# Logit columns sent through a DRAM scratch and read back as broadcast lines, in a four-layer graph network

### What does this kernel compute?

```python
def _gat_heads(x, adj, W, a):            # layer 1: 4 heads of 256, then once more with one head of 256
    Wh = jnp.einsum('bnf,hfo->bhno', x, W)
    f1 = jnp.einsum('bhno,ho->bhn', Wh, a[:, :O])      # own logit of a node
    f2 = jnp.einsum('bhno,ho->bhn', Wh, a[:, O:])      # its logit as a neighbour
    e = f1[:, :, :, None] + f2[:, :, None, :]
    e = jnp.where(e > 0, e, LEAKY_ALPHA * e)
    e = jnp.where(adj[None, None] > 0, e, NEG_INF)
    attn = jax.nn.softmax(e, axis=-1)
    return jnp.einsum('bhnm,bhmo->bhno', attn, Wh)
...
scores = jnp.einsum('bhqd,bhkd->bhqk', q, k) * scale    # layer 2: 8 heads of 32
attn = jax.nn.softmax(jnp.where(mask, -jnp.inf, scores), axis=-1)
out = jnp.einsum('bhqk,bhkd->bhqd', attn, v)
...
e = att_self + jnp.swapaxes(att_neigh, 1, 2)            # layer 4: one head of 128
alpha = jax.nn.softmax(jax.nn.leaky_relu(e, ALPHA) + NEG * (1.0 - adj), axis=-1)
```

### Which lines change?

No transposes, picks or outer sums are left for the logits and the reciprocals. The column is stored to a DRAM scratch by one DMA transfer and read back by another as a line that is the same in every partition (for F, the same in 32 partitions of a head). SP gets a list of its own for these transfers and for the loads and stores of the stream.

In layer 1 the eight logits of a node (four own, four as neighbour) become eight more columns of the head weights: 1032 columns, in three products of 344 in place of two of 512 and the product of the logits. ScalarE's leaky relu reads the line of one head from SBUF with the own logit as its bias, one instruction for each head, where it was one of 512 columns in PSUM. The copies to SBUF are three of a graph, and their tile has three slots in place of two. In chains C and E the leaky relu reads the line in place of PSUM, and what follows it works in SBUF. All lists are new.

```diff
 PE_ORDER = """
-B_oh.0:2 A_wh_hi.0:1 E_zT:6 C_pT:3 A_wh_lo.1:1 B_wh0.0:2 E_m.0:6 F_pTa.0:5 F_pTb.0:5 C_o:3 B_wh1.0:2 B_wh2.0:2 E_m.1:6
-B_wh3.0:2 D_zT:4 F_pTb.1:5 B_ol.1:2 E_am:6 F_pTa.1:5 D_k:4 A_s.0:1 C_hT:3 F_fT:5 F_o:5 F_rT:5 D_v:4 E_zT3:6 C_hid:3
-E_h:6 B_oh.1:2 A_wh_hi.1:1 F_out:5 B_wh0.1:2 A_s.1:1 A_pT.0:1 C_ffn:3 D_q:4 A_zT:0 E_fT:6 B_wh1.1:2 B_wh2.1:2
-B_wh3.1:2 A_pT.1:1 E_s:6 A_f:0 F_s:4 C_fT:2 B_ol.0:1 E_pT:6 C_s:2 A_wh_lo.0:0 E_o:6
+A_zT:0 A_pT.1:1 B_wh2.1:2 B_wh3.1:2 F_s:4 A_wh_f.0:0 E_pT:6 B_ol.0:1 E_o:6 A_wh_f.1:0 B_oh.0:1 A_wh_m.0:0 E_zT:5
+A_wh_m.1:0 B_wh0.0:1 B_wh1.0:1 E_m.0:5 F_pTa.0:4 A_wh_l.0:0 D_zT:3 B_wh2.0:1 F_pTb.0:4 C_pT:2 E_m.1:5 B_wh3.0:1 C_o:2
+F_pTa.1:4 F_pTb.1:4 E_am:5 D_k:3 B_ol.1:1 F_o:4 C_hT:2 D_v:3 A_wh_l.1:0 E_zT3:5 C_hid:2 E_h:5 B_oh.1:1 F_out:4
+B_wh0.1:1 B_wh1.1:1 A_pT.0:0 C_ffn:2 D_q:3
 """.split()
...
 POOL_ORDER = """
-C_rstd:5 C_fcopy:4 E_rstd:7 D_rstd:5 E_right:8 E_xb:7 B_lowh.0:3 A_fleft:2 A_fright:2 D_xb:5 C_hb:4 F_fcopy:6 A_rstd:1
-E_rstd3:7 C_low:4 E_fcopy:7 B_lowh.1:3 C_xb:1
+E_xb:12 D_rstd:10 B_lowh.0:8 E_rstd3:12 E_right:13 D_xb:10 A_rstd:6 C_hb:9 C_low:9 B_lowh.1:8 E_rstd:11 C_xb:6
+C_rstd:9
 """.split()
 
+SP_ORDER = """
+E_row:6 A_store.0:0 C_store:2 x_load:7 A_store.1:0 C_row:2 A_row.0:0 A_row.1:0 F_store:4 F_row:4 E_store:5 x_store:6
+""".split()
...
+        A_row_t = sb("A_row_t", [P, G, P * H0])
...
-        whs = sb("whs", [P, G, H0, D])
+        SLOTS = 3
+        whs = sb("whs", [P, SLOTS, FC + HD])
...
+        A_line = nc.dram_tensor("A_line", [GRAPHS, P * H0], F32, kind="Internal").ap()
+        C_line = nc.dram_tensor("C_line", [PAIRS, G * P], F32, kind="Internal").ap()
+        E_line = nc.dram_tensor("E_line", [PAIRS, G * P], F32, kind="Internal").ap()
+        F_line = nc.dram_tensor("F_line", [PAIRS, HPC, P * G * K], F32, kind="Internal").ap()
...
+        THIRDS = {"f": (slice(0, THIRD), 0, 0), "m": (slice(THIRD, 2 * THIRD), 1, 0), "l": (slice(2 * THIRD, 3 * THIRD), 1, 1)}
+
+        def third(part, s):
+
+            cols = THIRDS[part][0]
+            return cols, pA[:, THIRDS[part][1 + s], 0:THIRD]
...
+            def A_store(g, p, s):
+
+                done(sp, "A_whc_f", g)
+                sp.dma_start(A_line[g].rearrange("(m h) -> m h", h=H0), whs[:, g % SLOTS, H0:FC]).then_inc(S[f"A_store{s}"], 16)
+
+            def A_row(g, p, s):
+
+                sp.wait_ge(S[f"A_store{s}"], 16 * (p + 1))
+                before(sp, "A_leaky", g - G + 1)
+                sp.dma_start(A_row_t[:, s, :], wide(A_line[g])).then_inc(S[f"A_row{s}"], 16)
+
+            A_store, A_row = of_graph(A_store), of_graph(A_row)
+
+            def C_store(p):
+
+                both(sp, "B_whc", p)
+                with nc.allow_non_contiguous_dma(reason="one logit of every node"):
+                    sp.dma_start(C_line[p].rearrange("(g m) -> m g", g=G), wh2[:, :, D + 1]).then_inc(S["C_store"], 16)
+
+            def C_row(p):
+
+                sp.wait_ge(S["C_store"], 16 * (p + 1))
+                before(sp, "C_leaky", p)
+                sp.dma_start(C_row_t[:, :], wide(C_line[p])).then_inc(S["C_row"], 16)
+
+            def E_store(p):
+
+                done(sp, "E_hc", p)
+                with nc.allow_non_contiguous_dma(reason="one logit of every node"):
+                    sp.dma_start(E_line[p].rearrange("(g m) -> m g", g=G), E_h_t[:, :, F3 + 1]).then_inc(S["E_store"], 16)
+
+            def E_row(p):
+
+                sp.wait_ge(S["E_store"], 16 * (p + 1))
+                before(sp, "E_leaky", p)
+                sp.dma_start(E_row_t[:, :], wide(E_line[p])).then_inc(S["E_row"], 16)
+
+            def F_store(p):
+
+                done(sp, "F_recip", p)
+                sp.dma_start(F_line[p].rearrange("j (n q) -> n j q", q=G * K), F_rec[:, :, :, :].rearrange("p j g c -> p j (g c)"))\
+                    .then_inc(S["F_store"], 16)
+
+            def F_row(p):
+
+                sp.wait_ge(S["F_store"], 16 * (p + 1))
+                before(sp, "F_on", p)
+                at_first(p, sp, other_lows, WIJ)
+                sp.dma_start(F_rT_t[:, :], F_line[p].unsqueeze(1).to_broadcast([HPC, DH, P * G * K]))\
+                    .then_inc(S["F_row"], 16)
+
+            rounds(sp, SP_ORDER, {
+                "x_store": store, "x_load": x_load, "A_store.0": A_store[0], "A_store.1": A_store[1],
+                "A_row.0": A_row[0], "A_row.1": A_row[1], "C_store": C_store, "C_row": C_row,
+                "E_store": E_store, "E_row": E_row, "F_store": F_store, "F_row": F_row,
+            }, {("A_store.0", 3): staged_loads})
             sp.wait_ge(stored, 16 * PAIRS)
...
-            def A_fround(p):
-
-                done(act, "A_f", p)
-                before(act, "A_fright", p)
-                before(act, "A_fleft", p)
-                act.activation(A_f_t[:, :], pA[:, 0, 0:W], ACT.Copy).then_inc(S["A_fround"], 1)
-
-            def A_whc_hi(g, p, s):
-
-                done(act, "A_wh_hi", g)
-                before(act, "B_oh", g - G + 1)
-                act.activation(whs[:, s, 2:4, :].rearrange("p h d -> p (h d)"), pA[:, 1, :], ACT.Copy)\
-                    .then_inc(S["A_whc_hi"], 1)
-
-            def A_whc_lo(g, p, s):
-
-                done(act, "A_wh_lo", g)
-                before(act, "B_ol", g - G + 1)
-                act.activation(whs[:, s, 0:2, :].rearrange("p h d -> p (h d)"), pA[:, 0, :], ACT.Copy)\
-                    .then_inc(S["A_whc_lo"], 1)
+            def A_whc(part):
+
+                def step(g, p, s):
+                    cols, bank = third(part, s)
+                    done(act, "A_wh_" + part, g)
+                    if part != "l":
+                        before(act, "B_ol", g - SLOTS + 1)
+                    if part != "f":
+                        before(act, "B_oh", g - SLOTS + 1)
+                    act.activation(whs[:, g % SLOTS, cols], bank, ACT.Copy).then_inc(S["A_whc_" + part], 1)
+                return of_graph(step)
 
             def A_leaky(g, p, s):
 
-                done(act, "A_s", g)
-                act.activation(pA[:, s, :], pA[:, s, :], ACT.Prelu, alpha=SLOPE_L0).then_inc(S["A_leaky"], 1)
+                act.wait_ge(S[f"A_row{s}"], 16 * (p + 1))
+                before(act, "A_pT", g - G + 1)
+                row = A_row_t[:, s, :].rearrange("p (m h) -> p h m", h=H0)
+                for h in range(H0):
+                    last = act.activation(A_l[:, s, h, :], row[:, h, :], ACT.Prelu, bias=whs[:, g % SLOTS, h:h + 1], alpha=SLOPE_L0)
+                last.then_inc(S["A_leaky"], 1)
...
-            def leaky(chain, scores, own, slope):
+            def leaky(chain, t, row, own, slope):
 
                 def step(p):
-                    done(act, chain + "_s", p)
+                    act.wait_ge(S[chain + "_row"], 16 * (p + 1))
+                    before(act, chain + "_pT", p)
                     for s in range(G):
-                        one = scores[:, s * P:(s + 1) * P]
-                        last = act.activation(one, one, ACT.Prelu, bias=own[:, s, :], alpha=slope)
+                        last = act.activation(t[:, s, :], row[:, s * P:(s + 1) * P], ACT.Prelu, bias=own[:, s, :], alpha=slope)
                     last.then_inc(S[chain + "_leaky"], 1)
                 return step
...
+                wa = wa_dot[:, :, :, :].rearrange("p k t h -> p k (t h)")
+                dve.tensor_copy(wh_hl[0][:, :, 0:FC], wa).then_inc(wa_split, 1)
+                dve.wait_ge(wa_split, 1)
+                dve.tensor_tensor(wh_hl[1][:, :, 0:FC], wa, wh_hl[0][:, :, 0:FC].bitcast(F32), ALU.subtract).then_inc(wa_split, 1)
...
-            def copy(after, signal, dst, src):
-
-                def step(p):
-                    done(dve, after, p)
-                    dve.tensor_copy(dst, src).then_inc(S[signal], 1)
-                return step
...
-            def A_frest(p):
-
-                done(dve, "A_fround", p)
-                rest = slice(2 * QUAD, 4 * QUAD)
-                dve.tensor_tensor(A_f_t[rest, :], pA[rest, 0, 0:W], A_f_t[rest, :].bitcast(F32), ALU.subtract)\
-                   .then_inc(S["A_frest"], 1)
...
-                    last = mask_and_max(A_l[:, s, h, :], pA[:, s, h * P:(h + 1) * P], A_m[:, s, h:h + 1])
+                    last = mask_and_max(A_l[:, s, h, :], A_l[:, s, h, :], A_m[:, s, h:h + 1])
...
-            def F_fTc(p):
-
-                dve.wait_ge(S["F_rT"], RT_OPS * p + 1)
-                rows = slice(0, 3 * G * HEADS_L1)
-                dve.tensor_copy(F_fT_t[rows, :], pF[rows, 1, 0:P // 2].bitcast(BF16)).then_inc(S["F_rTc"], 1)
-
-            def F_rTc(p):
-
-                dve.wait_ge(S["F_rT"], RT_OPS * (p + 1))
-                dve.tensor_copy(F_rT_t[:, :], pF[:, 1, :]).then_inc(S["F_rTc"], 1)
+                    dve.wait_ge(S["F_store"], 16 * p)
+                dve.reciprocal(F_rec[:, :, :, :], F_sum[:, :, :, :]).then_inc(S["F_recip"], 1)
 
             def F_on(p):
 
                 done(dve, "F_o", p)
```

(144 more changed lines are left out.)

194 lines of the change are left out of this document (59 added, 135 removed).

### What did one profiled run look like?

The page is one execution under the profiler, slowest core; times in us unless marked ns, Lnnn a source line. Parts: engine busy times, 40 slices in busy tenths (PEclk is TensorE's granted clock), DMA queues, the critical chain, the costliest instruction groups (busy, mean ns, idle before and its releaser), DMA issues.

```text
span 2600.1 us, 64265 instructions
## 1 busy us (share of the span) xinstructions
PE 2509.9 (97%) x21569; PEld 2313.4 (89%) x21569; DVE 2204.7 (85%) x8352; ACT 2107.7 (81%) x5836; POOL 1307.7 (50%) x2279
## 2 busy tenths in 40 slices
PE   4899999999999999999999999999999999999985
PEld 3789999999999999999999999999999999999864
DVE  5588888888888888888888888888888888988874
ACT  3788888888888888888888888888888888888853
POOL 4545555555455455455455455555545545545431
PEclk9999999999999999999999999999999999999987
DMA  4000000000000000000000000000000000000000
GB/s 135 1 2 16 12 18 18 10 18 18 10 18 18 10 18 18 10 18 18 9 18 18 14 14 18 17 11 18 18 10 18 18 10 18 18 9 14 9 9 13
DMA packets 41287, 44.29 MB, mean 17 GB/s; under 512 B 2816, under 2 KB 40448, under 8 KB 40832
## 3 DMA queue, kind: packets, MB, share of 16 engines
q1 hardware_dynamic: 40816, 39.14, 4.7%
q10 hardware_dynamic: 144, 1.05, 0.1%
HBM read 23.40 MB, written 16.78 MB: 15 GB/s over the span
## 4 chain that ended last, share of the span: by engine, by line
PE 92%; ACT 2%; DVE 2%; issue 2%; POOL 1%; SPq 1%; DMA 0%; DVEq 0%; ACTq 0%; POOLq 0%
PE pA L1119 15%; PE pB L1226 14%; PE pB L1119 10%; PE pB L1193 9%; PE pE L1119 7%; PE pC L1119 7%; PE pF L1347 4%; PE pF L1119 3%; PE pF L1360 2%; PE pA L1334 2%; PE pE L1110 2%; PE pE L1425 2%; PE pC L1269 2%; PE pA L1186 2%; PE pE L1410 1%
## 5 line engine op out<-in xcount | busy, mean ns | idle before, releaser
L707 ACT ACTIVATE F_s_t<-F_s_t,F_m 128x128 f32<-128x128 f32 x1024 | 318.9, 396 | 0.0
L496 POOL TENSOR_TENSOR C_hid_low<-C_hid_t,C_hid_high 128x512 fp32r<-128x512 f32 x64 | 83.5, 1304 | 452.9 <-ACT C_hid_high L573 452.9
L1226 PE MATMUL pB<-wout_high,B_h_high 128*128 128x258 f32 x1024 | 307.5, 300 | 1.7 <-DVE B_h_low L926 1.0
L1226 PE MATMUL pB<-wout_low,B_h_high 128*128 128x258 f32 x1024 | 290.5, 284 | 0.0
L1226 PE MATMUL pB<-wout_high,B_h_low 128*128 128x258 f32 x1024 | 289.2, 282 | 0.0
L1193 PE MATMUL pB<-probs,whs 128*128 128x128 f32 x2048 | 279.6, 280 | 1.9 <-ACT wh L647 1.1
L1193 PEld LDWEIGHTS pB<-probs,whs 128*128 128x128 f32 x2048 | 251.0, 193 | 3.5 <-issue 3.0
L1119 PE MATMUL pA<-wh_high,A_hT_high 128*128 128x512 f32 x512 | 224.2, 438 | 5.1 <-POOL wh_low L398 5.1
L490 POOL TENSOR_TENSOR B_h_low<-B_e,B_h_high 128x512 fp32r<-128x512 f32 x128 | 164.3, 1284 | 89.0 <-ACT B_h_high L640 89.0
L1226 PEld LDWEIGHTS pB<-wout_high,B_h_high 128*128 128x128 f32 x1024 | 193.8, 189 | 10.3 <-DVE B_h_low L926 1.6
L1119 PE MATMUL pA<-wh_low,A_hT_high 128*128 128x512 f32 x512 | 202.8, 396 | 0.0
(11 more groups left out here) (269 smaller groups left out, 9789.2 us busy)
## 6 DMA issues: line engine op xcount, KB each, us to landing
xs<-in_x SPq DMA_DIRECT2D x64, 256.0 KB, 2.7
out_x<-xs SPq DMA_DIRECT2D x64, 256.0 KB, 2.1
probs<-in_a_heads ACTq DMA_DIRECT2D x1, 1024.0 KB, 5.4
F_pT<-in_w_heads SPq DMA_DIRECT2D x2, 512.0 KB, 7.2
xs<-in_w_out SPq DMA_DIRECT2D x1, 1024.0 KB, 9.8
F_s_t<-in_wijT SPq DMA_DIRECT2D x1, 512.0 KB, 5.8
C_h_t<-in_a_out SPq DMA_DIRECT2D x1, 256.0 KB, 10.0
D_q_t<-in_w SPq DMA_DIRECT2D x1, 256.0 KB, 7.0
```

The source lines that it names most:

```text
L707: last = act.activation(F_s_t[:, s, h, :], F_s_t[:, s, h, :], ACT.Exp, scale=-1.0, bias=F_m[:, s, h:h + 1])
L1226: last = pe.matmul(pB[:, 0, 0:D + 2], a, w[:, k, :], start=(k == 0 and i == 0), stop=(k == KH - 1 and i == 2))
```

### What were the times without the change?

| | before |
|---|---|
| time, median of 3 runs | 2607.76 us (2606.41 to 2609.33) |
| span of the profiled execution | 2600.1 us |
| mean granted TensorE clock in it | 0.989 |
| PE busy | 2509.9 us, 97% |
| DVE busy | 2204.7 us, 85% |
| ACT busy | 2107.7 us, 81% |
| POOL busy | 1307.7 us, 50% |
| chain that ended last | PE 92%, ACT 2%, DVE 2%, issue 2% |
| traffic with HBM | 40.2 MB, 15 GB/s |

### Faster or slower?

New time over old: 1.3272, so slower.

The kernel after takes 3460.48 us (3457.45 to 3462.77) against 2608.55 us before: a ratio of 1.3272, with a 95% interval of 1.3253 to 1.3291, or 852 us more. The prediction was 2518 us.

What follows compares the result with a forecast made beforehand. TensorE, busy for 97% of the span, was taken as the bound: 117 us removed and 19 us added left 98 us less, 2510 us; about 8 us given back with ScalarE nearly full made 2518 us, range 2475 to 2585 us.

Steps and rivals of the forecast that it cites:

- the price of a trip: Round trip through DRAM: 2.1 us for a transfer to land, so a store and a row at least 4.2 us.
- The sum: TensorE over 64 rounds: 117 us of work removed, 19 us of columns added, net 98 us less, 2510 us.
- its strongest way to end slower: DRAM round trip: half of one trip per pair open on TensorE, 64 x 2.1 = 134 us; slower overall had 0.11.
- The place of the waits: In-order queue of transfers: most lists leave a good part of a 40 us round between row and reader.
- the reciprocals of the attention: Among the rows read back from DRAM, these have the least room before their reader; no size given.
- TensorE as the only bound: TensorE, 97% busy, sets the time: work taken from its list shortens each round, from GpSimd or VectorE not.
- the eleven small matmuls and transposes: TensorE work removed from each pair: eleven small bf16 pieces at about 0.055 us, 0.60 us a round.
- ScalarE's load: ScalarE gets more work: 2282 us at most, 91% of 2510, still under TensorE but closer.
- the leaky relus of the four heads: ScalarE: one leaky relu of 0.594 us becomes four of about 0.34 us, 98 us more in all.
- the copies: ScalarE: six copies of a pair in place of four, at most 76 us more.

### Why was the prediction wrong?

**The main cause.** The kernel after is 852 us slower (3460.5 against 2608.6 us), and 744 us of this come from the way in which the columns of logits of chains C and E are stored: in 256 pieces of 4 bytes side by side. Such a store takes some 8 to 10 us until its row can be issued, the row another 4.0 to 4.5 us in the median, and in every round both trips end in a wait of ScalarE (777 us in all) and then of TensorE. With the same logits packed to pieces of 16 bytes, and nothing taken out, the kernel takes 2716 us. The rest adds up from the runs behind it: leaving out all trips saves another 39 us, making three adds of GpSimd narrow (a bias added to one column of each graph instead of 256) another 160 us, and what is then left, 2516.5 us, is 92 us below the kernel before; 744 + 39 + 160 - 92 = 851, the 852 us but for rounding.

**The step that failed: the price of a trip.** The sum put the trips at nothing, since the lists were to hide them. Where the prediction did price a trip, as its strongest way to end slower, it took 2.1 us for any transfer, from the landing of a 256 KB store to the output, which moves pieces of 1 KB; nothing in the trace before stores in 4-byte pieces, so the price was carried over to a form that it didn't cover. The store that was slowest moves 1 KB. This way named the right mechanism, the round trip, but at 4.2 us, half of one trip open in each round, 134 us in all; the two trips of C and E were 28.5 us of a round of 52.45 us. The measured time lies 816 us above its 2644 us. The trace before had a nearer row that was passed over: three loads of 1 KB in columns, in 128 pieces of 8 bytes, took 5.6 to 6.9 us to land. They stand among the loads at the start, where 256 KB in pieces of 1 KB took as long, and they read where these stores write, so they were a warning and not a price.

**What makes the store slow** is how the pieces lie. Spread to one piece in 64 bytes, 256 pieces of 4 bytes cost SyncE 8 us of waiting in the whole run instead of 317 us; half of the pieces, still side by side, took 7.66 us instead of 9.63 us; pieces of 8 bytes took 3.97 us, of 16 bytes 1.41 us. The large transfers behind them on the queue were not the cause: moved away, they gave 82 us back. Nor is it the sending: the 256th packet of a store starts about 1.1 us after its issue, and the row can be issued only some 7 to 8 us after that. What in the memory makes neighbours slow is not shown. The Trainium skill (DMA: Bandwidth & Descriptors, Specifications) says that transfers below 512 bytes cost a read-modify-write; all of these pieces are below it, and the ones of 16 bytes land in 1.4 to 2.7 us in the median, so its bound does not tell the slow stores here from the quick ones.

**The place of the waits.** The prediction held that most of the lists leave a good part of a round of 40 us between a row and its reader. For these two they left less: ScalarE's list reached the reader 7.0 us (chain E) and 11.0 us (chain C) after it had copied the logits out of PSUM (medians of 64 rounds, worked out). That was enough for a trip of a few microseconds: with packed stores, removing all trips was worth 39 us only. For a store of 8 to 10 us and its row it was not, and ScalarE stood still for 6.6 and 5.3 us of a round, in the median. The one that the prediction named as tightest, the reciprocals of the attention, cost nearly nothing (1.6 us of waiting).

**TensorE as the only bound** was the second step that failed, though it did not decide the outcome. The chain of the kernel before was matmuls back to back, and TensorE was busy in every microsecond of the middle of the run. But with four of the six matmuls of the logit product taken out of the kernel before, 32 us by the chain and 21 us of busy time, the time did not move (2603.6 against 2603.5 us, ratio 0.9997), and a wait of 0.39 us for a copy of ScalarE appeared in each round at TensorE's next step. A chain of matmuls without gaps shows that TensorE had work while the others ran; it does not show how much slack the others had. Only this one place of the list was tried; what the same cut gives elsewhere is open.

**What the sum left out: VectorE and GpSimd.** The prediction took nothing for VectorE, from which work is removed. Its busy time rose from 2205 to 2357 us. Instructions that read SBUF stood still while an add or a subtraction of GpSimd ran: a max of 0.28 us took 1.38 us beside an add of 1.34 us. Such waiting (what instructions take beyond the median of their form while GpSimd is idle) was about 15 us before the change and 241 us after it. With no trip at all it was 267 us, and a third of that (90 us) lies on the max steps, which read PSUM before; the others read SBUF before as well, and the new lists put them beside GpSimd. With no trip at all the kernel took 2677 us, and with GpSimd's three wide adds cut to one column as well, 2516.5 us, VectorE's busy time falling by 156 us; the same cut in the kernel before changed nothing (2604.9 against 2605.0 us). The Trainium skill (SBUF — State Buffer, SBUF: two separate sides) says that GpSimd and a VectorE instruction with two SBUF inputs take a shared pair of ports in turn, each for a whole instruction; the trace agrees to within 0.13 us: VectorE's max, 0.28 us long by itself, ended 0.15 us behind GpSimd's add.

**What was right, and what of it was luck.** The sum for TensorE was 98 us less and 2510 us: with the trips and GpSimd's wide adds gone, TensorE was busy for 93 us less than before and the kernel took 2516.5 us. (One term was too small: the eleven small matmuls and transposes, put at 0.60 us a round, take 0.83 us in the chain of the kernel before.) That this is so near the forecast of 2518 us is partly luck: the run leaves work out, and the chain that ended last in it is 41% ScalarE, 38% VectorE and 5% TensorE, so TensorE did not set that time by itself. ScalarE's load was bounded at 2282 us and was 2242 us, because two misses cancelled: the leaky relus of the four heads cost 155 us more instead of 98 us, and the copies 14 us more instead of up to 76 us. A leaky relu of one head took 0.548 us instead of 0.34 us: it reads every fourth number of its line. The one of the last layer took 0.393 us when it read its line in order, and 0.522 us when the packed stores made it read every fourth number.

### What carries over to other kernels?

Price a transfer from a row with the same pieces, not the same engine or the same bytes. For columns, pack the numbers of a node to 16 bytes in SBUF before they are stored; 64 bytes from piece to piece made the store quick too, but reading such a line back was not tried. Before work is taken from the busiest engine, take a little of it out as a trial: if the time stands still, look at which wait took its place. When an operand moves from PSUM to SBUF, or the lists are made anew, look at what GpSimd does at the same time.

### What did the runs show of the hardware that was not expected?

- A store of 1 KB in 256 neighbouring pieces of 4 bytes takes 9.6 us until SyncE sees it completed, though its last packet starts about 1.1 us after the issue; one of 8 KB in 512 pieces of 16 bytes takes 2.7 us.
- A VectorE instruction that reads two operands from SBUF can wait for nearly a whole instruction of GpSimd: 1.1 us more on one of 0.28 us, and 160 us of the run came back when three adds of 1.3 us in a round were made narrow.
- The granted clock of TensorE fell to 0.76 on average, between its levels of 2.4 and 1.2 GHz, behind a stretch in which the engine was half idle. With the same 21121 matmuls TensorE was busy for 2672 us at a mean clock of 0.881, and for 2461 us at 0.981 with the packed stores.
